# Four graph layers on one core: one-hots moved to ScalarE, broadcast multiplies cut into pieces, weight splits moved forward

**Profiler page.** One profiled execution on the slowest core, in us unless ns is written; L12 is line 12 of the kernel. 1 busy time (PEld: TensorE's weight loads), 2 busy tenths in 40 slices (PEclk: granted clock), 3 DMA queues, 4 the chain that ended last, 5 costly groups with the idle time before them and its releaser, 6 DMA issues. The chain is left out here.

```text
span 9878.1 us, 87195 instructions
## 1 busy us (share of the span) xinstructions
PE 4816.8 (49%) x22020; PEld 3051.5 (31%) x22027; DVE 6095.4 (62%) x9048; ACT 3117.8 (32%) x7643; POOL 5983.6 (61%) x5692
## 2 busy tenths in 40 slices
PE   6210064654333327777777749333335677743333
PEld 3210053543222223444444423222223333322222
DVE  6100196335989869999999964455547999941111
ACT  0840002331000006777777753000003666620000
POOL 3777500002777737777777730677765777757775
PEclk5555587776555557888888875555557999975555
DMA  1000001998777741111111118655552333320001
GB/s 32 4 4 4 20 0 27 294 293 255 224 222 223 223 116 20 20 20 20 20 20 20 20 9 279 181 162 160 161 140 83 99 99 98 99 32 14 14 14 12
DMA packets 340671, 927.96 MB, mean 94 GB/s; under 512 B 157224, under 2 KB 191296, under 8 KB 327829
## 3 DMA queue, kind: packets, MB, share of 16 engines
q0 software_dynamic: 260032, 608.93, 24.3%
q1 hardware_dynamic: 80552, 318.17, 10.4%
HBM read 641.94 MB, written 284.76 MB: 94 GB/s over the span
## 5 line engine op out<-in xcount | busy, mean ns | idle before, releaser
L742 POOL DMA_INDIRECT work<-z_tab,idxz x1632 | 1860.2, 1140 | 2016.0 <-ACTq L733 1519.3
L695 PE MATMUL ps<-work 128*128 128x391 bf16 x9792 | 1924.3, 358 | 909.1 <-ACT work L658 686.0
L768 PE MATMUL ps<-work 128*64 128x125 f32 (+2 forms) x4896 | 1104.8, 415 | 2340.0 <-DVE work L1007 1637.6
L768 PEld LDWEIGHTS ps<-work 128*64 128x64 f32 (+2 forms) x4896 | 860.0, 190 | 2586.0 <-issue 2502.5
L695 PEld LDWEIGHTS ps<-work 128*128 128x128 bf16 x9792 | 1003.8, 105 | 1836.8 <-ACT work L658 751.9
L658 ACT ACTIVATE work<-work 128x96 bf16<-128x96 bf16 x4488 | 1211.5, 360 | 118.0 <-DVE work L623 114.7
L593 POOL DMA_INDIRECT work<-zl_tab,idx x816 | 954.4, 1170 | 374.5 <-issue 263.1
L1000 DVE TENSOR_TENSOR work<-work,basis 128x1024 f32<-128x1024 f32 x612 | 724.4, 1225 | 647.2 <-DMA work<-z_tab,idxz 646.6
L593 POOL DMA_INDIRECT work<-h_tab,idx x816 | 776.6, 952 | 370.9 <-issue 248.4
L278 POOL DMA_INDIRECT rec_tab<-basis,idx x782 | 778.9, 996 | 351.1 <-issue 246.5
L742 POOL DMA_INDIRECT work<-y_tab,idx x816 | 798.2, 978 | 318.3 <-issue 248.4
(11 more groups left out here) (296 smaller groups left out, 6295.4 us busy)
## 6 DMA issues: line engine op xcount, KB each, us to landing
z_tab<-work SPq DMA_DIRECT2D x100, 1680.0 KB
z_tab<-work SPq DMA_DIRECT2D x100, 700.0 KB
work<-z_tab,idxz POOLq DMA_INDIRECT x1632, 4.0
work<-ew_tab SPq DMA_DIRECT2D x102, 256.0 KB
z_tab<-work SPq DMA_DIRECT2D x100, 195.0 KB
work<-h_tab,idx POOLq DMA_INDIRECT x816
work<-t_tab,idx POOLq DMA_INDIRECT x816
work<-zl_tab,idx POOLq DMA_INDIRECT x816, 2.8
```

The lines of the kernel that those rows point to most:

```text
L695: mm = pe.matmul(ps[:, 2 * u + h, 0:HW], w, ohr[:, x, k, h * HW:(h + 1) * HW], start=False, stop=False, skip_group_check=True)
L742: gp.indirect_dma_start(rows[:, x, k, :], None, table, bass.IndirectOffsetOnAxis(ap=idx[:, g * G + k:g * G + k + 1], axis=0)).then_inc(s[f ...
L768: mm = pe.matmul(flat[0:F, bass.ds(to[k], P)], out_of(x, k), local[:, x, k, :], start=False, stop=False, skip_group_check=True)
```

**Timings so far.**

- time, median of 3 runs: 9893.12 us (9891.65 to 9899.06)
- the profiled execution, its time: 9879.64 us
- its span in the trace: 9878.1 us
- busy: VectorE (DVE) / GpSimd (POOL) / ScalarE (ACT) / TensorE (PE): 6095.4 / 5983.6 / 3117.8 / 4816.8 us
- gathers of y_tab rows (layer 3), one: 978 ns, 816 of them
- one-hots of `local_phase` on VectorE, one group: 687 ns (4 tiles), 1203 ns (8 tiles)
- VectorE's last sum over 9 kernels (layer 2), one: 4119 ns, 102 of them

**Reference program.**

```python
# layer 0: messages from a small network on the edge weight, summed over dst
msg = tensor_product(h[src], relu(edge_weight @ w1 + b1) @ w2 + b2, sphere(edge_attr_3))
out = zeros.at[dst].add(msg)

# layer 1: spline convolutions; K = 125 kernels, 8 of them per edge
def spline_conv(x, row, col, basis, idx, W, b):
    z = einsum('ni,kio->nko', x, W).reshape(N * K, Fout)      # the table z2 (64 wide), z3 (32 wide)
    msg = einsum('es,eso->eo', basis, z[col[:, None] * K + idx])
    return segment_sum(msg, row, N) / maximum(segment_sum(ones, row, N), 1) + b
h = elu(spline_conv(ones, ..., stn1)); h = elu(spline_conv(h, ..., stn2)); h = elu(h @ w3 + b3)
t = h @ w4 + b4
basis2, idx2 = spline_basis(clip(pseudo + t[col] - t[row], 0, 1))
out = spline_conv(x, row, col, basis2, idx2, conv_w, conv_b)

# layer 2: 9 kernels on edge_attr_2, summed over dst, divided by the degree, plus a linear term
messages = einsum('ek,ei,kio->eo', basis9, x[row], weight)

# layer 3: three normalized neighbour sums over (row, col), a ratio, a linear map
```

**Change tried.**

1. In `local_phase` the one-hots are made by ScalarE (`relu(1 - (n - src)^2)`), no longer by a comparison on VectorE.
2. The broadcast multiplies of the messages are issued in shorter pieces: four of 512 elements instead of two of 1024 in `spline_conv`, four of 576 instead of one of 2304 in `nine_kernels`.
3. The sum over the 9 kernels is four additions (halves of 4, 2 and 1, then the ninth) instead of one `tensor_reduce` over a strided view.
4. The weights of z2 and z3 are loaded, split into three bf16 parts and stored to DRAM (`part_tab`) in the bucketing block, once its dst degrees are taken; a node block ahead of each table loads the stacked parts into `wst`. `table_block` splits the node features only.
5. After the first convolution one product with 128 columns (`w1` and `last` side by side) gives sums and degrees, instead of two with 64.
6. The two node blocks between z2's phase and layer 0 are one; their VectorE work is interleaved.

The diff, cut to its core:

```diff
+        passes_of = {64: [[(0, 0), (0, 1)], [(1, 0), (1, 1)], [(0, 2), (2, 0)]], ...}
+        stacks_of = {64: [[0, 1], [2, 0]], 32: [[0, 0, 0, 1], [1, 2]]}
+        def load_parts(sp, wst, F):
+            for u, stack in enumerate(stacks_of[F]):
+                K = len(stack) * F
+                sp.dma_start(wst[0:K, u], part_tab[F][0:K, u]).then_inc(parts_loaded[F], 16)
...
 # bucketing block, sync
+                sp.wait_ge(s["taken"], CHUNKS)
+                load_piece(0)
+                load_piece(1)
+                for n, (F, c) in enumerate(pieces):          # 10 pieces of 25 kernels
+                    sp.wait_ge(s["w_low"], n + 1)
+                    for u, stack in enumerate(stacks_of[F]):
+                        for b, k in enumerate(stack):
+                            sp.dma_start(part_tab[F][b * F:(b + 1) * F, u, 25 * F * c:25 * F * (c + 1)], w_part[0:F, k, 0:25 * F]
+                                         ).then_inc(s["w_saved"], 16)
+                    if n + 2 < len(pieces):
+                        load_piece(n + 2)
 # bucketing block, scalar (vector: the two subtractions)
+                    a.activation(w_part[0:F, 0, 0:25 * F], w_raw[0:F, n % 2, 0:25 * F], ACT.Copy).then_inc(s["w_high"], 1)
+                    a.wait_ge(s["w_residual"], n + 1)
+                    a.activation(w_part[0:F, 1, 0:25 * F], w_res[0:F, 0:25 * F], ACT.Copy).then_inc(s["w_middle"], 1)
...
 # local_phase
-                            v.tensor_tensor(local[:, x], bc(iota_n[:, None, :], [EP, G, P]),
-                                            bc(srcl[:, bass.ds(g * G, G)][:, :, None], [EP, G, P]), ALU.is_equal).then_inc(s[f"onehot{x}"], 1)
+                @block.scalar
+                def _(a):
+                    with a.Fori(0, ROUNDS) as i:
+                        for x in range(3):
+                            g = 3 * i + x
+                            a.wait_ge(s[f"scattered{x}"], i + 1)
+                            for k in range(G):
+                                o = a.activation(square[:, x, k, :], iota_n[:, :], ACT.Square, bias=srcl[:, bass.ds(g * G + k, 1)], scale=-1.0)
+                            o.then_inc(s["squared"], 1)
+                            a.wait_ge(s["squared"], g + 1)
+                            a.activation(local[:, x], square[:, x], ACT.Relu, bias=1.0, scale=-1.0).then_inc(s[f"onehot{x}"], 1)
...
 # node block after the first convolution
-                for k, w in enumerate((w1, last)):
-                    if k:
-                        pe.wait_ge(s["read"], 1)
-                    for b in range(8):
-                        mm = pe.matmul(ps[0:64, b, 0:HW], w, sums[:, b * HW:(b + 1) * HW], start=True, stop=True)
-                    mm.then_inc(s["product"], 1)
+                for b in range(8):
+                    mm = pe.matmul(ps[:, b, 0:HW], w1last, sums[:, b * HW:(b + 1) * HW], start=True, stop=True)
+                mm.then_inc(s["product"], 1)
...
 # spline_conv
-                    o = v.tensor_tensor(prod[:, :, 4 * d1:4 * d1 + 4], rows[...4 * F].rearrange("p g (k f) -> p g k f", k=4),
-                                        bc(weights[:, :, 4 * d1:4 * d1 + 4, None], [EP, G, 4, F]), ALU.mult)
+                    for few in (slice(0, G // 2), slice(G // 2, G)):
+                        o = v.tensor_tensor(prod[:, few, 4 * d1:4 * d1 + 4], rows[:, x, few, ...],
+                                            bc(weights[:, few, 4 * d1:4 * d1 + 4, None], [EP, G // 2, 4, F]), ALU.mult)
...
 # table_block
-                    sp.dma_start(wraw.rearrange("i (k o) -> i k o", k=KN), weight.rearrange("k i o -> i k o")).then_inc(s["weight"], 16)
+                    pe.wait_ge(parts_loaded[F], 16 * len(stacks))
...
 # nine_kernels
-                v.tensor_tensor(prod, rows[:, x]..., bc(weights[:, :, None], [EP, G * 9, C]), ALU.mult).then_inc(s["products"], 1)
-                v.wait_ge(s["products"], g + 1)
-                v.tensor_reduce(msg[:, x], prod.rearrange("p (g k) f -> p g f k", k=9), AX.X, ALU.add).then_inc(s[f"message{x}"], 1)
+                for few in range(4):
+                    here = slice(few * G * 9 // 4, (few + 1) * G * 9 // 4)
+                    o = v.tensor_tensor(prod[:, here], rows[:, x, ...], bc(weights[:, here, None], [EP, G * 9 // 4, C]), ALU.mult)
+                o.then_inc(s["products"], 1)
+                v.wait_ge(s["products"], 4 * g + 1)
+                by_kernel = prod.rearrange("p (g k) f -> p g k f", k=9)
+                for n, half in enumerate((4, 2, 1)):
+                    v.tensor_tensor(by_kernel[:, :, 0:half], by_kernel[:, :, 0:half], by_kernel[:, :, half:2 * half], ALU.add
+                                    ).then_inc(s["products"], 1)
+                    v.wait_ge(s["products"], 4 * g + n + 2)
+                v.tensor_tensor(msg[:, x], by_kernel[:, :, 0], by_kernel[:, :, 8], ALU.add).then_inc(s[f"message{x}"], 1)
```

More of the change, by code:

```diff
@@ L78, in build @@
         zl2_tab = dram("zl2_tab", (N, 288))
+        part_tab = {F: dram(f"part_tab{F}", (128, 2, KN * F), BF16) for F in (64, 32)}
+        parts_loaded = {F: sem(f"parts_loaded{F}") for F in (64, 32)}
+        passes_of = {64: [[(0, 0), (0, 1)], [(1, 0), (1, 1)], [(0, 2), (2, 0)]],
+                     32: [[(0, 0), (1, 0), (2, 0), (0, 1)], [(1, 1), (0, 2)]]}
+        stacks_of = {64: [[0, 1], [2, 0]], 32: [[0, 0, 0, 1], [1, 2]]}
[3 more added lines that the diff above has]
+                sp.dma_start(wst[0:K, u], part_tab[F][0:K, u]).then_inc(parts_loaded[F], 16)
         y3_tab = dram("y3_tab", (N, 34))
@@ L254, in build @@
         assert at[0] <= T * (NT + 1) // 2
+        w_raw, w_res, w_part = carve(64, [2, 1600]), carve(64, [1600]), carve(64, [3, 1600], BF16)
+        assert at[0] <= T * (NT + 1) // 2 + T * NT // 2
+        pieces = [(F, c) for F in (64, 32) for c in range(5)]
+        saves = [sum(len(stack) for stack in stacks_of[F]) for F, c in pieces]
         at[0] = at_small
@@ L257, in build @@
             s = rank_sems = {k: sem("rank_" + k) for k in ("const", "step", "counted", "copied", "summed", "base", "offset", "stored", "stored_offsets", "loaded", "offsets",
-                                                "ranked", "read", "product", "index", "moved0", "moved1", "dst", "squared", "local_d", "taken")}
+                                                "ranked", "read", "product", "index", "moved0", "moved1", "dst", "squared", "local_d", "taken", "raw0", "raw1", "w_high", "w_residual",
+                                                "w_middle", "w_low", "w_saved")}
             PIECES = 7
@@ L293, in _, with load_piece @@
                 sp.wait_ge(s["offsets"], 16)
+                kernels = {64: A["L1_gnn_stn2_w"], 32: A["L1_gnn_conv_w"]}
+                def load_piece(n):
+                    F, c = pieces[n]
+                    sp.dma_start(w_raw[0:F, n % 2, 0:25 * F].rearrange("i (k o) -> i k o", k=25),
+                                 kernels[F][25 * c:25 * c + 25].rearrange("k i o -> i k o")).then_inc(s[f"raw{n % 2}"], 16)
+                sp.wait_ge(s["taken"], CHUNKS)
[9 more added lines that the diff above has]
+                        load_piece(n + 2)
+                sp.wait_ge(s["w_saved"], 16 * sum(saves))
             @block.tensor
@@ L337, in _ @@
                     a.activation(local_d[:, x], square_d[:, x], ACT.Relu, bias=1.0, scale=-1.0).then_inc(s["local_d"], 1)
+                for n, (F, c) in enumerate(pieces):
+                    a.wait_ge(s[f"raw{n % 2}"], 16 * (n // 2 + 1))
+                    if n:
+                        a.wait_ge(s["w_low"], n)
+                        a.wait_ge(s["w_saved"], 16 * sum(saves[0:n]))
+                    a.activation(w_part[0:F, 0, 0:25 * F], w_raw[0:F, n % 2, 0:25 * F], ACT.Copy).then_inc(s["w_high"], 1)
+                    a.wait_ge(s["w_residual"], n + 1)
+                    a.activation(w_part[0:F, 1, 0:25 * F], w_res[0:F, 0:25 * F], ACT.Copy).then_inc(s["w_middle"], 1)
             @block.vector
@@ L413, in _ @@
                 v.tensor_copy(deg_d[:, :], ps[0:P, 3, 0:NT])
+                for n, (F, c) in enumerate(pieces):
+                    v.wait_ge(s["w_high"], n + 1)
+                    v.tensor_tensor(w_res[0:F, 0:25 * F], w_raw[0:F, n % 2, 0:25 * F], w_part[0:F, 0, 0:25 * F], ALU.subtract
+                                    ).then_inc(s["w_residual"], 1)
+                    v.wait_ge(s["w_middle"], n + 1)
+                    v.tensor_tensor(w_part[0:F, 2, 0:25 * F], w_res[0:F, 0:25 * F], w_part[0:F, 1, 0:25 * F], ALU.subtract
+                                    ).then_inc(s["w_low"], 1)
         at[0] = 0
@@ L711, in _ @@
                         env["sp"](sp)
-        local_sems = {k: sem("local_" + k) for k in ["window", "products"] + [f"{k}{x}" for k in ("message", "onehot", "scattered")
+        local_sems = {k: sem("local_" + k) for k in ["window", "products", "squared"] + [f"{k}{x}" for k in ("message", "onehot", "scattered")
```

(92 more changed lines are left out.)

6 lines of the change are left out of this document (1 added, 5 removed).

**Outcome.** Faster: a run takes 4.4% less time than it did.

The changed kernel takes 9453.45 us (median; 9446.16 to 9463.51) against 9893.97 us: a ratio of 0.9555, 95% interval 0.9538 to 0.9571. The profiled execution's span is 9458.0 us, 420.1 us shorter.

What follows compares the result with a forecast made beforehand. The prediction took GpSimd's gathers, held by VectorE's broadcast multiplies, to set the pace wherever the change touches a gather phase. It summed 280 us in gathers and 150 us between phases to 430 us, so 9465 us, range 9380 to 9600.

Steps and rivals of the forecast that it cites:

- 280 us in the gathers: Gather phases: 165 us back for z_tab, 95 us for zl_tab and 20 us in the last phase.
- 150 us between the phases: Between gather phases: 65 us for z2's weights, 45 for z3's, 10 for one product, 30 for joined blocks.
- GpSimd sets the pace, VectorE's work as such is off the path: Gather phases touched by the change: z_tab gathers hold GpSimd 1140 ns each, zl_tab 1170 ns, waiting for almost nothing else.
- the rival: Gather phases: VectorE or ScalarE's one-hots become the pace, 600 us more, about 10350 us; chance of slower 0.03.
- Broadcast multiplies are what holds a gather: A gather issued during a broadcast multiply ends about 0.8 us after it; excess 307 us in z_tab, 178 us in zl_tab.
- Pieces of about 0.65 us halve the mean wait behind a multiply: z_tab and zl_tab phases: held gathers can pass between shorter multiplies, halving the mean wait, though more multiplies are hit.
- 165 us in the z_tab phases, 95 us for zl_tab, 20 us for y_tab: Time expected back in the gather phases from shorter multiplies and one-hots on ScalarE.
- Between the phases: 65 us for z2's weights and 10 for the one product instead of two, 45 us for z3's weights, 30 us for the joined node blocks: Savings expected while GpSimd waits between gather phases; z2's weights were loaded and split from 1618.7 to 1684.0 us.
- The moved work is hidden under the bucketing's stores: Bucketing: weight loading and splitting moves under its stores, where ScalarE and VectorE are idle for hundreds of us.

**Why the prediction was right, and where a step of it was not.**

The forecast was 9465 us by a sum of 280 us in the gathers and 150 us between the phases. Measured were 9453 us against 9894; in the traces of the two kernels, whose spans differ by 420 us, the gathers' phases are 304 us shorter and the stretches between them 131 us, less 11 us that the bucketing took. The main cause is that VectorE holds GpSimd's gathers less. GpSimd's indirect DMAs run one after another and set the pace of every edge phase; one takes 0.95 us by itself, and where it was issued while VectorE ran an instruction with two SBUF inputs, it ended 0.82 us after that instruction. The gathers of z_tab (the two spline tables) went from 1140 to 1030 ns, of zl_tab (layer 2) from 1170 to 1049, of y_tab (layer 3) from 978 to 943. That the second SBUF input does it is shown by a run with the multiplies as long as before but with one input in PSUM: 728 gathers were issued during them, none was held, and the kernel took 9366 us, where the same whole multiplies from SBUF took 9570 us.

The Trainium skill, "SBUF — State Buffer", section "Who interferes with whom", has a rule that fits: a VectorE instruction with two SBUF inputs contends with a GpSimd instruction that reads SBUF, and a tensor_reduce doesn't contend. The traces agree with both, if a gather counts as such an instruction (its row numbers stand in SBUF): 101 of 102 gathers issued during layer 2's multiply were held, none of 301 during its reduce.

Step by step:

- *GpSimd sets the pace, VectorE's work as such is off the path.* Right for the kernel before and the changed one: in the 64-wide spline phase VectorE is busy for 979 of 1098 us after the change, ScalarE with its one-hots for 385, and neither became the pace, as the rival had it. It is not a law: with pieces and the old reduce VectorE was busy for 1128 of layer 2's 1173 us, GpSimd waited 13 us for it, and the kernel took 9506 us.
- *Broadcast multiplies are what holds a gather.* Too narrow. Additions and subtractions without any broadcast hold as well (87 of 87 gathers issued 0.4 to 0.5 us into an addition of 1024 elements); what counts for the long holds is two inputs in SBUF. In the spline phases before the change no gather was issued between the start of an addition of 1024 and 1.0 us into it, so none was held there.
- *Pieces of about 0.65 us halve the mean wait behind a multiply.* They took 0.69 and 0.76 us. Right in layer 2: whole multiplies again cost 96 us there, with gathers at 1167 ns. In the 64-wide spline phase it depends on the rest: with the one-hots still on VectorE the pieces shorten the phase from 1196.5 to 1153.5 us, with the one-hots on ScalarE they change it from 1091.6 to 1097.8 us. After the change 87 gathers start within the same 0.1 us of an addition, so the two engines run in step there and the holds aren't spread evenly; a mean over all moments of issue, which the estimate was, is not what happens.
- *165 us in the z_tab phases, 95 us for zl_tab, 20 us for y_tab.* Measured 178, 98 and 28 us. The first is partly luck. Summed over the held gathers, what they took beyond 0.95 us was 220 us behind multiplies and 94 us behind one-hots before the change, and 84 us behind multiplies and 52 us behind additions after it. The additions were in no term of the sum, and the holds behind multiplies fell by more than half. The two changes can't be priced one by one: the one-hots on ScalarE alone, with whole multiplies, shorten the two spline phases by 105 and 51 us, the pieces alone by 43 and 45 us, both together by 99 and 79 us, as each moves the other's place.
- *The change from a reduce to additions* was in no term of the sum. It matters: with the reduce put back layer 2 took 55 us longer. VectorE then hardly waited for rows, its multiplies started straight behind other work, and 22 gathers were held through all four pieces of a multiply; why they did not pass between two pieces, as others did, stays open.
- *Between the phases: 65 us for z2's weights and 10 for the one product instead of two, 45 us for z3's weights, 30 us for the joined node blocks.* Measured 71.5, 37.9 and 21.5 us. With the weights split in the tables again the kernel took 9557 us, 103 us more (79 us between the traces), and z2's and z3's stores started 63 and 35 us later, so this work did stand alone on the path; the rest of z2's start, 8 us, is left for the one product. z3's share was set by likeness to z2's and came out high; so did that of the joined blocks, of which the trace before showed only the whole gap.
- *The moved work is hidden under the bucketing's stores.* Nearly: the split's subtractions have two SBUF inputs, 16 of the 782 stores ended 0.82 us after one of them, and the mean went from 996 to 1011 ns, 11 us that the prediction did not count.

**What to carry to other kernels.**

Where GpSimd issues indirect DMAs back to back, look at their mean duration by phase and at what VectorE runs when a long one is issued. Here two SBUF inputs held the DMAs, while reduces and instructions with a second input from PSUM held none, so work with two SBUF inputs goes to ScalarE, into PSUM, or into shorter pieces. A single tensor input is no promise: the comparisons with a column of scalars held theirs by about 0.1 us. Before estimating a mean wait, look at whether the two engines run in step, since then one added or removed instruction decides which DMAs are hit. Weight preparation that needs no result of the kernel belongs under the first long stretch with idle engines.

**What the runs showed of the hardware that was not expected.**

A gather held behind VectorE can be held through several instructions in a row: 3.85 us behind a bf16 multiply and four pieces of 0.75 us, though in other places a gather passed between two such pieces. A comparison of one SBUF tensor with a column of scalars held, in the kernel before, all 198 gathers that were issued at least 0.1 us into it, to 0.82 us after its end, as the instructions with two SBUF inputs did; why, no run tells. A multiply with one PSUM input took the same time as with both in SBUF (2.56 us for 2304 elements), so moving a small operand to PSUM cost one short copy for a group (0.21 us on ScalarE in layer 2) and nothing in the multiply.
